# A decoder layer with routed experts: normalisation, choices and shared expert by parts, and the token scatter on four semaphores

### Which function is being tuned?

```python
def _layernorm(x, axis=-1, eps=1e-05):
    m = jnp.mean(x, axis=axis, keepdims=True)
    v = jnp.var(x, axis=axis, keepdims=True)
    return (x - m) / jnp.sqrt(v + eps)
...
    def _L0_ffn_ref(x, Wr, Wg, Wu, Wd, Sg, Su, Sd):
        xf = x.reshape(T, d)
        shared = jax.nn.silu(xf @ Sg) * (xf @ Su) @ Sd
        probs = jax.nn.softmax(xf @ Wr, axis=-1)
        topk_p, topk_i = jax.lax.top_k(probs, K)
        cw = jnp.zeros((T, n_exp), x.dtype).at[jnp.arange(T)[:, None], topk_i].add(topk_p)
        def step(acc, ew):
            wg, wu, wd, c = ew
            y = jax.nn.silu(xf @ wg) * (xf @ wu) @ wd
            return (acc + y * c[:, None], None)
        routed, _ = jax.lax.scan(step, jnp.zeros_like(xf), (Wg, Wu, Wd, cw.T))
        return (routed + shared).reshape(b, s, d)
...
    x = x + _L0_attn_ref(_layernorm(x, axis=-1), ...)
    x = x + _L0_xattn_ref(_layernorm(x, axis=-1), ctx_768, ...)
    x = x + _L0_ffn_ref(_layernorm(x, axis=-1), ...)
```

### What was edited?

The third normalisation is done by pairs of tiles inside the loop of cross attention: statistics on VectorE, square roots on ScalarE, the first six pairs normalised on GpSimd and the last two on VectorE. Transposes and routing follow by pairs, in part between the last steps of cross attention, and the choices are made for two halves of the tokens. The running sum over the tiles becomes part of the counting matmuls, which now have bf16 operands and accumulate in one bank. The shared expert goes over chunks with its whole width (both halves of the weights accumulate into the output) instead of over halves; its first steps stand ahead of the counts, its rest behind the places. The scatter goes over the first choices of all tiles and then the second ones; each instruction waits for the one four before it, on four semaphores. The weights of the choices (softmax) move behind the tiles. The diff, cut to its core:

```diff
+            for h in range(NH - 2):
+                pool.wait_ge(s_ln3, 1 if h < 3 else 2)
+                for i in range(HT * h, HT * (h + 1)):
+                    nm = nc.gpsimd.tensor_scalar(xe[:, i, :], resid[:, i, :], mv[:, i, 0:1], rstd[:, i:i + 1],
+                                                 ALU.subtract, ALU.mult)
+                nm.then_inc(s_n3, 1)
+
+
+            pool.wait_ge(s_n3, NH - 2)
+            pool.wait_ge(s_n3v, 2)
             pool.wait_ge(s_zero, 17)
-            for t in range(TILES):
-                for r in range(TOPK):
+            for r in range(TOPK):
+                pool.wait_ge(s_place, r + 1)
+                for t in range(TILES):
+                    n = TILES * r + t
+                    after(pool, s_scatter[n % 4], 16 * (n // 4))
                     nc.gpsimd.indirect_dma_start(x_slots, bass.IndirectOffsetOnAxis(ap=place_i[:, r, t:t + 1], axis=0),
-                                                 xe[:, t, :], None).then_inc(s_scatter, 16)
+                                                 xe[:, t, :], None).then_inc(s_scatter[n % 4], 16)
...
+            def expert_in(h):
+
+                if h < NH - 2:
+                    pe.wait_ge(s_n3, h + 1)
+                else:
+                    pe.wait_ge(s_n3v, h + 1 - (NH - 2))
+                if h == 1:
+                    pe.wait_ge(s_xq, NH)
+                if h == 2:
+                    pe.wait_ge(s_xp, NH)
+                if h == 6:
+                    pe.wait_ge(s_fT, 3)
+                if h == 7:
+                    pe.wait_ge(s_xoT, NH)
+                for k in range(KD):
+                    for t in range(HT):
+                        mm = nc.tensor.transpose(ps[:, T3_BANK[h], k * HW + t * P:k * HW + (t + 1) * P],
+                                                 xe[:, HT * h + t, k * P:(k + 1) * P], ident[:])
+                mm.then_inc(s_T3, 1)
+
+            def router(h):
+
+                g = h // (NH // 2)
+                pe.wait_ge(s_fT, h + 1)
+                after(pe, s_res2, NH * g)
+                for i in range(HT * h, HT * (h + 1)):
+                    for k in range(KD):
+                        mm = nc.tensor.matmul(ps[:, 6 - 2 * g, i % (TILES // 2) * E_ROUTED:(i % (TILES // 2) + 1) * E_ROUTED],
+                                              fT[:, k, i * P:(i + 1) * P], wr_sb[:, k, :], start=(k == 0), stop=(k == KD - 1))
+                mm.then_inc(s_lg_ps, 1)
+
+            def counts(g):
+
+                pe.wait_ge(s_tri, 2)
+                pe.wait_ge(s_picked, g + 1)
+                if g == 0:
+                    pe.wait_ge(s_fT, 2)
+                ct = ps[:, 7, 0:(TILES + 1) * E_ROUTED].rearrange("p (t e) -> p t e", e=E_ROUTED)
+                for t in range(TILES // 2 * g, TILES // 2 * (g + 1)):
+                    later = slice(0 if t == 0 else t, TILES + 1)
+                    nc.tensor.matmul(ct[:, later, :], ones_bf[:],
+                                     picked[:, t:t + 1, :].to_broadcast([P, TILES + 1 - t, E_ROUTED]),
+                                     start=(t == 0), stop=False)
+                if g == 1:
+                    nc.tensor.matmul(ct[:, 0:TILES, :], not_before[:], picked, start=False, stop=True).then_inc(s_count_ps, 1)
+
+            def gate_up(m, c):
+
+                pe.wait_ge(s_wcur[m], 48)
+                pe.wait_ge(s_fT, HT * (c + 1))
+                after(pe, s_hid, KD * (c - 1) + m + 1)
+                if c == 0:
+                    pe.wait_ge(s_fT, 7)
+                for a in range(2):
+                    for k in range(KD):
+                        mm = nc.tensor.matmul(ps[:, 2 * m + a, :], wcur[:, m, (2 * a + k) * F:(2 * a + k + 1) * F],
+                                              fT[:, k, c * CHUNK:(c + 1) * CHUNK], start=(k == 0), stop=(k == KD - 1))
+                mm.then_inc(s_gu, 1)
+
+            def down(c):
+
+                pe.wait_ge(s_hid, KD * (c + 1))
+                if c == 0:
+                    pe.wait_ge(s_fT, NH)
+                    pe.wait_ge(s_lg, 2)
+                after(pe, s_acc, c)
+                for t in range(CT):
+                    for m in range(KD):
+                        mm = nc.tensor.matmul(ps[:, 4 + t // 2, (t % 2) * D:(t % 2 + 1) * D],
+                                              hid[c % 2][:, m, t * P:(t + 1) * P], wcur[:, m, 4 * F:],
+                                              start=(m == 0), stop=(m == KD - 1))
+                mm.then_inc(s_y, 1)
+
+            for h in range(-2, NH + 1):
...
+            expert_in(1)
+            cross_values(NH - 1)
+            for h in range(2, 6):
+                expert_in(h)
+            router(0)
+            cross_project(NH - 1)
+            expert_in(6)
+            for h in range(1, 5):
+                router(h)
+            expert_in(7)
+            for h in range(5, NH):
+                router(h)
+            gate_up(0, 0)
+            gate_up(1, 0)
+            counts(0)
+            counts(1)
+            gate_up(0, 1)
+            gate_up(1, 1)
+            down(0)
+            gate_up(0, 2)
+            gate_up(1, 2)
+            down(1)
+            gate_up(0, 3)
+            gate_up(1, 3)
+            down(2)
+            down(3)
...
+            def half_root3(h):
+                act.wait_ge(s_var3, h + 1)
+                i = slice(HT * h, HT * (h + 1))
+                nc.scalar.activation(std[:, i], std[:, i], ACT.Sqrt).then_inc(s_std3, 1)
...
+                if h == 5:
+                    for k in range(3):
+                        half_root3(k)
+                if h == 7:
+                    bring_in(ACT.Sqrt, 3)
+                    for k in range(3, 6):
+                        half_root3(k)
...
+            bring_in(ACT.Sqrt, 4)
+            expert_in(0)
+            expert_in(1)
+            half_root3(6)
+            for h in range(2, 7):
+                expert_in(h)
+            half_root3(7)
+            expert_in(7)
+            bring_in(ACT.Silu, 5)
...
+                nc.vector.drain()
+                for i in range(HT * h, HT * (h + 1)):
+                    nc.vector.bn_aggr(mv[:, i, :], stats[:, i, :])
+                nc.vector.drain()
+                nc.vector.tensor_scalar(std[:, HT * h:HT * (h + 1)], mv[:, HT * h:HT * (h + 1), 1], EPS, None, ALU.add)\
+                    .then_inc(s_var3, 1)
+
+            def rstd3(first, last):
+                dve.wait_ge(s_std3, last)
+                nc.vector.reciprocal(rstd[:, HT * first:HT * last], std[:, HT * first:HT * last]).then_inc(s_ln3, 1)
+
+            def normed3(h, n):
+                dve.wait_ge(s_ln3, n)
+                for i in range(HT * h, HT * (h + 1)):
+                    nm = nc.vector.tensor_scalar(xe[:, i, :], resid[:, i, :], mv[:, i, 0:1], rstd[:, i:i + 1],
+                                                 ALU.subtract, ALU.mult)
+                nm.then_inc(s_n3v, 1)
+
+            def choices(g):
+
+                ts = slice(TILES // 2 * g, TILES // 2 * (g + 1))
+                shape = [P, TILES // 2, E_ROUTED]
+                dve.wait_ge(s_lg_ps, NH // 2 * (g + 1))
+                nc.vector.tensor_copy(logit[:, ts, :], ps[:, 6 - 2 * g, 0:TILES // 2 * E_ROUTED].rearrange("p (t e) -> p t e", e=E_ROUTED))\
+                    .then_inc(s_lg, 1)
+                nc.vector.drain()
+                for t in range(ts.start, ts.stop):
+                    nc.vector.max(top[:, t, :], logit[:, t, :])
+                nc.vector.drain()
+                for t in range(ts.start, ts.stop):
+                    nc.vector.max_index(topi[:, t, :], top[:, t, :], logit[:, t, :])
+                nc.vector.drain()
+                nc.vector.tensor_copy(topf[:, ts, :], topi[:, ts, 0:2])
+                nc.vector.drain()
+                for r in range(TOPK):
+                    nc.vector.tensor_tensor(pick[r][:, ts, :], eidx[:].unsqueeze(1).to_broadcast(shape),
+                                            topf[:, ts, r:r + 1].to_broadcast(shape), ALU.is_equal)
+                nc.vector.drain()
+                nc.vector.tensor_tensor(picked[:, ts, :], pick[0][:, ts, :], pick[1][:, ts, :], ALU.add).then_inc(s_picked, 1)
+
+            def hidden(c, m):
+
+                n = KD * c + m
+                dve.wait_ge(s_silu, n + 1)
+                after(dve, s_y, c - 1)
+                nc.vector.tensor_tensor(hid[c % 2][:, m, :], silu[:, m, :], ps[:, 2 * m + 1, :], ALU.mult).then_inc(s_hid, 1)
+
+            def accumulate(c):
+                rc = resid[:, c * CT:(c + 1) * CT, :].rearrange("p t d -> p (t d)")
+                dve.wait_ge(s_y, c + 1)
+                dve.wait_ge(s_n3, min(2 * (c + 1), NH - 2))
+                nc.vector.tensor_tensor(rc, rc, ps[:, 4:6, :].rearrange("p a n -> p (a n)"), ALU.add).then_inc(s_acc, 1)
+
...
+                if h == NH - 1:
+                    rstd3(6, 7)
+                    normed3(6, 3)
...
+                if h == 4:
+                    rstd3(0, 3)
+                    tables()
```

(162 more changed lines are left out.)

82 lines of the change are left out of this document (22 added, 60 removed).

### What did one profiled run look like?

One profiled execution on the slowest core, in us unless ns is written; L12 is line 12 of the kernel. 1 busy time (PEld: TensorE's weight loads), 2 busy tenths in 40 slices (PEclk: granted clock), 3 DMA queues, 4 the chain that ended last, 5 costly groups with the idle time before them and its releaser, 6 DMA issues.

```text
span 764.6 us, 14609 instructions
## 1 busy us (share of the span) xinstructions
PE 599.8 (78%) x4741; PEld 339.1 (44%) x4742; DVE 353.8 (46%) x1001; ACT 408.5 (53%) x530; POOL 260.1 (34%) x271
## 2 busy tenths in 40 slices
PE   0799815999999999999986899866464298899950
PEld 0444402334444444444445677646432146666630
DVE  1507992333443343333332678764464243444435
ACT  2134325999999999999992556423200002333316
POOL 3015633971980694000003332100057300444440
PEclk9999956999999999999998999995578589999985
DMA  9800005555555555555536500000012201434428
GB/s 270 294 0 0 1 0 91 93 91 85 94 89 96 95 94 89 95 94 94 92 77 187 146 1 3 2 1 0 0 62 104 82 1 39 134 124 129 132 96 296
DMA packets 53291, 66.36 MB, mean 87 GB/s; under 512 B 10593, under 2 KB 44386, under 8 KB 53250
## 3 DMA queue, kind: packets, MB, share of 16 engines
q1 hardware_dynamic: 47346, 53.40, 32.2%
q0 software_dynamic: 3792, 10.36, 3.7%
q10 hardware_dynamic: 2112, 2.10, 0.8%
HBM read 22.04 MB, written 18.61 MB: 53 GB/s over the span
## 4 chain that ended last, share of the span: by engine, by line
PE 50%; SPq 15%; DVE 13%; DMA 7%; issue 5%; ACT 4%; another core or an unknown queue 4%; POOL 1%; DVEq 0%; ACTq 0%; POOLq 0%
SPq L375 14%; PE ps L667 9%; PE ps L679 7%; PE ps L972 6%; DMA kstack<-parts 5%; PE ps L912 3%; PE ps L987 3%; PE ps L566 2%; PE ps L767 2%; PE ps L784 2%; PE ps L889 2%; PE ps L847 2%; PE ps L964 1%; PE ps L559 1%
## 5 line engine op out<-in xcount | busy, mean ns | idle before, releaser
L1432 DVE TENSOR_TENSOR ps<-ps,within 128x128 f32<-128x128 f32 x256 | 75.7, 296 | 168.2 <-PE ps L667 163.8
L667 PE MATMUL ps<-qstack,kstack 96*128 96x512 bf16 (+3 forms) x704 | 136.1, 328 | 18.4 <-DMA kstack<-parts 18.2
L1114 ACT ACTIVATE pT<-ps,shift 128x1024 f32<-128x1024 f32 x128 | 136.9, 1126 | 16.0 <-PE ps L667 15.1
L667 PEld LDWEIGHTS ps<-qstack,kstack 96*128 96x128 bf16 x704 | 58.9, 99 | 90.6 <-issue 19.4
L679 PE MATMUL ps<-pT,vcur 128*32 128x256 f32 x1024 | 80.9, 388 | 0.0
L545 POOL DMA_INDIRECT y_tok<-ftmp,dest_i x47 | 44.9, 954 | 93.7 <-DVE ftmp L1751 93.1
L527 POOL TENSOR_SCALAR xn<-resid,mv,rstd 128x256 f32<-128x256 f32 x16 | 19.4, 1221 | 156.8 <-DVE rstd L1544 156.8
L1114 ACT ACTIVATE xn<-ps,shift 128x1024 f32<-128x1024 f32 x64 | 71.5, 1117 | 1.7 <-PE ps L667 0.8
L1114 ACT ACTIVATE xnT<-ps,shift 128x1024 f32<-128x1024 f32 x64 | 71.6, 1119 | 0.2 <-PE ps L679 0.2
L539 POOL DMA_INDIRECT x_slots<-val,place_i x32 | 31.5, 984 | 87.7 <-DVE place_i L1662 78.2
L972 PE MATMUL ps<-parts,xnT 128*128 x188 | 52.6, 403 | 6.1 <-issue 5.1
(11 more groups left out here) (283 smaller groups left out, 1046.6 us busy)
## 6 DMA issues: line engine op xcount, KB each, us to landing
qstack<-parts SPq DMA_DIRECT2D x192, 64.0 KB, 2.3
kstack<-parts SPq DMA_DIRECT2D x192, 64.0 KB, 2.4
x_slots<-wcur SPq DMA_DIRECT2D x1, 6016.0 KB, 20.8
kT<-x_slots SPq DMA_DIRECT2D x47, 128.0 KB
resid<-in_x_dram SPq DMA_DIRECT2D x4, 512.0 KB, 5.5
parts<-in_L_ffn_Wg_dram SPq DMA_DIRECT2D x16, 128.0 KB, 2.3
parts<-in_L_ffn_Wu_dram SPq DMA_DIRECT2D x16, 128.0 KB, 2.3
parts<-in_L_ffn_Wd_dram SPq DMA_DIRECT2D x16, 128.0 KB, 2.4
```

Of the source, the lines that this page charges most:

```text
L667: mm = nc.tensor.matmul(ps[:, score_bank(g3, kt) + g, a - lo:z - lo], kstack[:, r, 1 - sign, kt * P:(kt + 1) * P], qstack[:, r, sign, a:z] ...
L1114: nc.scalar.activation(pT_ring[kt % 4], two_banks(score_bank(g3, kt)).rearrange("p a n -> p (a n)"), ACT.Exp, bias=shift[:]).then_inc(s_ex ...
L1432: nc.vector.tensor_tensor(blk, blk, within[:], ALU.mult).then_inc(s_diag, 1)
```

### How long did it take before?

| what | us |
|---|---|
| time, median of 3 runs (lowest to highest) | 761.14 (760.27 to 764.86) |
| the profiled execution: its own time / the span of its trace | 766.68 / 764.6 |
| busy in the span: TensorE (PE) / ScalarE (ACT) / VectorE (DVE) / GpSimd (POOL) | 599.8 / 408.5 / 353.8 / 260.1 |

### What happened to the run time?

Faster: a run takes 3.5% less time than it did.

The changed kernel takes 737.16 us (median of 4 runs, 734.76 to 738.32) against 763.0 us (760.27 to 767.52) before: ratio 0.965, 95% interval 0.959 to 0.971, or 26 us less. Its profiled execution took 738.06 us, with a span of 736.3 us.

A forecast was written before the change was run, and what follows sets the result against it. The prediction took a chain through several engines around the change as the bound. Tiles starting at about 590 instead of near 640 gave at best 50 us less; weighed against the 29.9 us wait, 39 off: 722 us, 704 to 746.

The forecast's parts named there:

- The places came earlier: Between cross attention and the tiles: first places 27 to 31 us behind cross attention, scatter from about 547 until 588 us.
- a reading of the change: Behind cross attention: only one eighth of the normalisation and three eighths of the routing were to be left there.
- The limit of four in flight: In the scatter: four in flight hardly bind, since the loads start 1.5 us behind the last issue.
- the shared expert's end: On TensorE: 41 us of steps begun near 526 end near 580, destinations some 8 us later, both strands meet about 590.
- the 29.9 us wait: One ScalarE activation in the shared expert: if its wait lasts until the scatter's end, tiles start near 625, about 745 us.
- The other side: Extra VectorE and ScalarE work lengthens last cross attention steps, wait grows with throttled scatters: 770 us; slower had chance 0.02.

### Why was the prediction right in its range and too low in its middle?

The prediction was 722 us with a range of 704 to 746; 737.16 was measured, 26 us under the 763.0 of before where 39 had been forecast.

**What made the kernel faster.** Normalising, routing and choosing by parts and starting the shared expert before the counts let the tiles of the routed experts start at 608.4 us instead of 640.4, 31.9 us earlier. The two traces split this. The scatter starts 17.2 us earlier (543.5 for 560.8). In both kernels the shared expert then waits until the scatter is over for reports of TensorE, that is for semaphores that it raises; this wait ends 17.3 us earlier (588.7 for 605.9). Behind that wait 19.8 us of shared expert and destinations are left instead of 34.4, 14.7 us less, since six of the eight gate and up steps were reported before its end, and three in the old order. The tile phase gives back 3.0 us (98.8 for 95.7, to the last copy of a result in the chain of waits) and the end 0.6: 28.3 us between the two traces, and 26 between the medians.

**The places came earlier, as forecast.** The prediction put the scatter at 547 to 588 us; it ran from 543.5 to 584.0. The first places came 24.3 us behind cross attention where 27 to 31 had been put, although a reading of the change was wrong: seven eighths of the routing, and not three, lay behind the last projection of cross attention (56 of 64 matmuls, 518.8 to 528.6 us). TensorE had less idle time in this stretch, and its granted clock helped: before, it was 0.50 of full speed, the 1.2 GHz level, in all of 516 to 556 us, with TensorE 22.5 us busy; in the changed kernel it was 0.80, 0.69, 0.99 and 0.84 in the four stretches of 10 us, with TensorE 36.9 us busy. How much the clock can do here shows in a run of the kernel before in which only the scatter was changed: its clock read 0.59 and 0.75 in the first 20 us instead of 0.50, and its scatter started 7.3 us earlier (553.4 for 560.8), though its cross attention had ended only 1.1 us earlier. So not all of the 17.2 us need be due to the new order.

**The limit of four in flight does nothing, as forecast.** Without it and with one semaphore the kernel took 740.57 us, and from the first scatter instruction to the tiles 65.2 us instead of 64.9. An instruction of the scatter lands 2.4 us after its start and the fourth behind it starts 5.1 us after it, so four are never in flight. The Trainium skill, "DMA: Bandwidth & Descriptors", section "Anatomy of one DMA — SWDGE (gpsimd) path", fits 2.0 us plus the bytes over 436 GB/s; for the 131,072 bytes of one instruction that is an estimate of 2.3 us, and the 2.4 us of the trace agrees.

**The step that failed is the shared expert's end.** The prediction had it at about 580 us and the tiles at 590 if nothing held it, put a doubt on the 29.9 us wait that one ScalarE activation had shown under the scatter before, and took 11 us off the gain for that doubt. With the scatter left out the last addition did start at 582.6 and the tiles at 590.4, so that part of the sum was right. But with the scatter the wait came back in full, 12.2 and 18.5 us on ScalarE, and lasted until 4.7 us behind the end of the last scatter instruction. That was the case for which the prediction expected the tiles near 625 and 745 us; they started at 608.4, as less of the shared expert was left than the half it assumed. Between the two it chose a value that neither case gives.

**The cause of the wait** is the pace of the scatter. While its instructions follow each other every 1.27 us, TensorE's semaphores are raised up to 24.9 us after its steps end; the few of VectorE and ScalarE in that time are on time. It does not begin at once: a step that ended 13 us after the scatter's start (556.84) was answered within 0.1 us, the next one (560.27) 9.4 us late. With the scatter left out, or put behind the shared expert (717.24 and 754.57 us), none is late. With 1.39 us from one scatter instruction to the next, which making each wait for the landing of the one two before brings, a single VectorE addition of the shared expert waits 4.5 us and the kernel takes 723.97 us. With 1.55 us, from a fill on GpSimd between the instructions that waits for no landing, no report is late and the kernel takes 725.14 us. A smaller fill left the distance at 1.29 us, and a wait of 25.5 us and a time of 737.43 us. That the held reports, and not the scatter's own length, cost the most follows from the same runs: a slower scatter made the kernel 12 to 13 us faster.

**What holds the reports is open.** The pace is not all of it: at the same 1.39 us the kernel before had reports of TensorE up to 7.7 us late and two of VectorE 1.5 and 1.7 us, so TensorE is not the only engine that it reaches. One rival stands untested, the recording of the trace, which loses records under the same burst (last section).

**What of the gain is independent of that wait.** With each scatter instruction waiting for the landing of the one two before it, the kernel before takes 747.18 us and the changed one 723.97: the reordering is worth 23 us there, near the 26 measured without it. But this run of the kernel before is the one whose scatter started 7.3 us earlier at a higher clock; without that lead the 23 would be about 30 (an estimate from these two traces).

**The other side did not happen.** The prediction named longer steps of cross attention and a wait that grows with the throttled scatter, for 770 us. The last addition of cross attention ended at 519.2 us instead of 516.8, 2.4 us later (3 were forecast); in the six edited runs of the changed kernel, which has the same code up to there, it ended anywhere from 516.5 to 522.6. The wait hardly grew: 30.7 us in two pieces on ScalarE, for 29.9.

### What carries over to other kernels?

When two strands of work meet at one point, start the long one early and also look at what the other strand does to it while both run: here the scatter that was hidden under the shared expert held it up, at a cost of 12 to 13 us that a slower scatter gave back. A wait that a profile gives to nobody can be pinned down by comparing the end of each step with the moment at which its semaphore rises, engine by engine. Where a burst of small DMAs runs beside TensorE work that other engines wait for, try a slightly slower burst (here 1.39 or 1.55 us an instruction instead of 1.27); a limit on those in flight acts only if it is lower than what the landing time lets be in flight (here 2.4 us at 1.27 us apart, about two). What the same code does in two runs can differ by several us when the granted clock differs, so compare the clock of a stretch before a difference in it is put down to an edit.

### What did the runs show of the hardware?

- TensorE's semaphores rose late only under the burst of indirect DMAs: on time for the first 13 us or more, then up to 24.9 us late in the changed kernel and 25.4 in the one before, the last of them together 4.2 to 4.8 us after the end of the burst's last instruction. VectorE's were late only in the kernel before with 1.39 us from one scatter instruction to the next, by up to 1.7 us, as far as the records go. The data itself was not late: in the changed kernel the packets of every scatter instruction were done 2.0 to 2.4 us after its start, to the last one.
- 47 indirect DMAs that come about 2 us apart, in the tile phase of both kernels, hold nothing up.
- The Trainium skill, "DMA: Bandwidth & Descriptors", section "Why a DMA increments its semaphore by 16 and not by 1", says that all 16 engines post an increment each for a DMA that GpSimd issues. The traces agree as far as their records go: 32 instructions would be 512 increments, and 460 stand in the trace at 1.55 us an instruction. At 1.27 us only 135 do (110 before the change), and at 1.39 us 197; with the scatter put behind the shared expert it is 286 at 1.29 us. So the traces lose most of the increments' records in the same runs in which TensorE's are late.
- What holds the reports in such a burst stays open: the path of the increments themselves, that of their records in the profile, or something else. Every run here has a recorded span, so none can tell these apart, or shows whether reports are held when nothing is recorded.
- The Trainium skill, "NOTIFIC — the notification-queue block", section "Overflow: three behaviours, one of which stalls the engine", says that this block holds producers back rather than losing a record inside it; no run here shows whether that plays a part.
